# Attention 0 maxima split into bf16 parts by TensorE and ScalarE, with new orders on every engine

## The diff under test

VectorE's stage `nm0` (four short instructions for each of four groups, and the wait after each) is gone, and with it `nparts` and `nrest`. TensorE now turns the fp32 maxima of a group with two matmuls against the fp32 identity; ScalarE copies the result out as bf16, which is part one. TensorE then turns the maxima again into the same bank and subtracts part one (a matmul with the negated bf16 identity), ScalarE copies part two; and a third round gives part three. The three parts of a group lie in one buffer on 8 partitions, two groups at a time, and three DMAs of one row each write them into the stack instead of one of three rows. The plans of TensorE, ScalarE, VectorE and SyncE are all new orders: among other things `fold` comes ahead of `up`, the first lookup (`topl:0`) comes between the maxima 18 and 19 and the second after maximum 25, where both came after maximum 31, and `pick:0` comes ahead of 15 score products where it came ahead of 9. SyncE issues `ones` ahead of the `fold`, `wup` and `wdown` weights, and `tables` behind them.

```diff
 PE_PLAN = """
-    warm:0/0 norm0:0/1 k0:0/2 q0:0/3 up:0/4 up:1/5 up:2/0 fold:0/12 up:3/3 max0:0/4 max0:1/5 max0:2/0 max0:3/1 max0:4/2 down:0/4
-    max0:5/5 downon:0 max0:6/3 max0:7/0 max0:8/1 sim:0/25 v0:0/4 nm0:0/3 max0:9/0 sim:1/25 sc0:0/1 max0:10/3 warm:1/2 max0:11/5
-    sc0:1/0 max0:12/2 table:0/1 max0:13/0 table:1/1 sc0:2/4 warm:2/1 max0:14/1 table:2/4 max0:15/3 sc0:3/5 max0:16/2 max0:17/0
-    pv0:0 warm:3/1 sc0:4/4 max0:18/1 sc0:5/5 max0:19/3 sc0:6/2 max0:20/4 max0:21/0 max0:22/5 max0:23/1 max0:24/3 max0:25/4
-    max0:26/0 max0:27/5 pv0:1 max0:28/1 sc0:7/3 pv0:2 nm0:1/4 table:3/0 table:4/4 sc0:8/0 warm:4/2 max0:29/3 sc0:9/2 max0:30/5
-    pv0:3 table:5/0 max0:31/1 sc0:10/2 warm:5/3 sc0:11/5 pv0:4 warm:6/3 table:6/4 nm0:2/1 turnw:0/3 nm0:3/1 sc0:12/0 pv0:5
-    warm:7/2 sc0:13/5 sc0:14/3 sc0:15/2 pv0:6 sc0:16/0 sc0:17/4 sc0:18/5 sc0:19/3 sc0:20/2 pv0:7 sc0:21/1 sc0:22/0 pv0:8 pv0:9
-    pick:0/4 sc0:23/5 turnw:1/3 pick:1/2 table:7/3 pick:2/4 sc0:24/3 pv0:10 pick:3/1 sc0:25/0 sc0:26/2 pv0:11 warm:8/5 sc0:27/3
-    sc0:28/4 sc0:29/5 warm:9/0 sc0:30/2 sc0:31/1 pv0:12 pv0:13 pick:4/0 pv0:14 pick:5/3 pv0:15 pick:6/4 spread:0/5 spread:1/2
-    spread:2/1 ctx0:0/0 ctx0:1/5 spread:3/2 pick:7/1 mix:0/3 flip0:0/2 mixon:0 proj0:0/4 spread:4/1 flip0:1/0 spread:5/5 proj0:1/2
-    spread:6/1 spread:7/0 mix:1/5 norm1:0/3 mixon:1 query1:0/1 kv1:0/4 turnq:0/2 warm:10/0 max1:0/35 max1:1/01 norm1:1/4 kv1:1/2
-    quant:0/3 nm1:0/5 max1:2/40 max1:3/12 sc1:0/35 sc1:1/40 nm1:1/3 pv1:0 pv1:1 sc1:2/15 sc1:3/24 pv1:2 ctx1:0/0 pv1:3 warm:11/3
-    warm:12/1 ctx1:1/5 flip1:0/2 flip1:1/4 proj1:0/3
+    warm:0/0 norm0:0/1 k0:0/2 q0:0/3 fold:0/45 up:0/0 up:1/1 up:2/2 up:3/3 max0:0/4 max0:1/5 max0:2/0 max0:3/1 down:0/2 max0:4/3
+    downon:0 max0:5/4 max0:6/5 max0:7/0 max0:8/1 sim:0/32 nm0:0/4 sim:1/53 max0:9/0 table:0/2 max0:10/1 max0:11/5 nmb:0 table:1/3
+    nmc:0 sc0:0/2 max0:12/0 warm:1/4 sc0:1/3 table:2/4 warm:2/2 max0:13/2 sc0:2/4 table:3/1 warm:3/5 max0:14/5 max0:15/0 v0:0/2
+    max0:16/1 max0:17/3 max0:18/5 warm:4/4 sc0:3/2 nm0:1/4 pv0:0 nmb:1 max0:19/0 table:4/1 sc0:4/3 nmc:1 max0:20/5 max0:21/2
+    max0:22/4 pv0:1 table:5/1 max0:23/0 warm:5/5 warm:6/5 max0:24/5 sc0:5/3 sc0:6/2 turnw:0/4 nm0:2/0 sc0:7/5 sc0:8/1 nmb:2
+    sc0:9/3 pv0:2 table:6/2 max0:25/5 nmc:2 sc0:10/1 sc0:11/0 pv0:3 max0:26/5 sc0:12/3 pv0:4 warm:7/1 sc0:13/1 pv0:5 sc0:14/0
+    warm:8/3 sc0:15/3 max0:27/2 max0:28/4 max0:29/1 warm:9/5 max0:30/5 turnw:1/0 sc0:16/2 max0:31/3 pv0:6 pick:0/4 sc0:17/0
+    nm0:3/1 sc0:18/2 pv0:7 nmb:3 sc0:19/5 sc0:20/3 sc0:21/0 nmc:3 sc0:22/2 pick:1/1 sc0:23/4 pick:2/5 pv0:8 pick:3/1 sc0:24/5
+    sc0:25/3 pv0:9 table:7/1 sc0:26/0 pv0:10 sc0:27/2 pv0:11 spread:0/4 sc0:28/1 sc0:29/5 pv0:12 spread:1/3 sc0:30/0 pv0:13
+    sc0:31/2 pv0:14 pick:4/1 pv0:15 spread:2/4 pick:5/5 ctx0:0/3 spread:3/0 pick:6/2 pick:7/4 ctx0:1/1 mix:0/5 flip0:0/0 mixon:0
+    flip0:1/2 spread:4/4 spread:5/3 proj0:0/1 spread:6/0 spread:7/2 proj0:1/4 mix:1/3 norm1:0/1 mixon:1 query1:0/5 kv1:0/0
+    max1:0/24 max1:1/13 norm1:1/5 turnq:0/0 warm:10/2 kv1:1/2 nm1:0/4 max1:2/50 max1:3/13 sc1:0/24 sc1:1/50 quant:0/2 nm1:1/1
+    pv1:0 pv1:1 sc1:2/43 sc1:3/50 pv1:2 ctx1:0/2 pv1:3 warm:11/1 warm:12/4 ctx1:1/3 flip1:0/5 flip1:1/0 proj1:0/1
...
 ACT_PLAN = """
-    norm0:0 init:0 k0:0 init:1 q0:0 up:0 up:1 up:2 fold:0 up:3 down:0 sim:0 nm0:0 sim:1 sc0:0 sc0:1 firsts:0 v0:0 firsts:1 sc0:2
-    seconds:0 seconds:1 firsts:2 sc0:3 sc0:4 sc0:5 nm0:1 firsts:3 sc0:6 sc0:7 seconds:2 sc0:8 sc0:9 texp:0 firsts:4 nm0:2
-    seconds:3 firsts:5 seconds:4 sc0:10 sc0:11 turnw:0 seconds:5 sc0:12 firsts:6 sc0:13 texp:1 sc0:14 sc0:15 nm0:3 sc0:16 sc0:17
-    sc0:18 sc0:19 sc0:20 init:2 turnw:1 firsts:7 sc0:21 sc0:22 seconds:6 sc0:23 sc0:24 seconds:7 sc0:25 sc0:26 sc0:27 tanh:0
-    sc0:28 sc0:29 ev0:0 sc0:30 sc0:31 spread:0 ev0:1 spread:1 spread:2 spread:3 flip0:0 tanh:1 spread:4 flip0:1 spread:5 gate:0
-    spread:6 proj0:0 proj0:1 spread:7 norm1:0 gate:1 query1:0 kv1:0 turnq:0 norm1:1 kv1:1 quant:0 sc1:0 sc1:1 sc1:2 sc1:3
-    shrink1:0 ev1:0 sc1:4 sc1:5 sc1:6 sc1:7 own1:0 ev1:1 out1:0 flip1:0 flip1:1
+    init:0 init:1 norm0:0 k0:0 q0:0 fold:0 up:0 up:1 up:2 up:3 down:0 sim:0 nm0:0 sim:1 firsts:0 nmb:0 nmc:0 firsts:1 seconds:0
+    seconds:1 sc0:0 texp:0 firsts:2 firsts:3 sc0:1 sc0:2 v0:0 nm0:1 nmb:1 sc0:3 seconds:2 nmc:1 firsts:4 seconds:3 init:2 sc0:4
+    firsts:5 nm0:2 sc0:5 sc0:6 seconds:4 sc0:7 texp:1 nmb:2 sc0:8 nmc:2 sc0:9 sc0:10 seconds:5 sc0:11 sc0:12 firsts:6 turnw:0
+    sc0:13 sc0:14 sc0:15 turnw:1 sc0:16 nm0:3 sc0:17 nmb:3 sc0:18 nmc:3 sc0:19 sc0:20 tanh:0 sc0:21 sc0:22 sc0:23 firsts:7 sc0:24
+    seconds:6 sc0:25 sc0:26 seconds:7 sc0:27 sc0:28 spread:0 sc0:29 spread:1 sc0:30 sc0:31 ev0:0 ev0:1 spread:2 spread:3 tanh:1
+    flip0:0 flip0:1 gate:0 spread:4 spread:5 proj0:0 spread:6 spread:7 proj0:1 norm1:0 gate:1 query1:0 kv1:0 norm1:1 turnq:0 kv1:1
+    sc1:0 sc1:1 sc1:2 sc1:3 quant:0 shrink1:0 ev1:0 sc1:4 sc1:5 sc1:6 sc1:7 out1:0 own1:0 ev1:1 flip1:0 flip1:1
 """
 DVE_PLAN = """
-    clear:0 zeros:0 norm0:0 splitk:0 splitq:0 hs:0 hs:1 max0:0 max0:1 hs:2 hs:3 max0:2 max0:3 max0:4 max0:5 max0:6 max0:7 nm0:0
-    max0:8 topv:0 max0:9 topv:1 topi:0 topi:1 max0:10 max0:11 max0:12 max0:13 max0:14 max0:15 max0:16 max0:17 max0:18 max0:19
-    max0:20 max0:21 max0:22 max0:23 max0:24 max0:25 max0:26 nm0:1 topp:0 max0:27 max0:28 max0:29 max0:30 topw:0 max0:31 nm0:2
-    nm0:3 topl:0 topp:1 topw:1 lowhot:0 hots:0 topl:1 hots:1 hots:2 onehot:0 pick:0 hots:3 onehot:1 pick:1 gather:0 gather:1
-    pick:2 hots:4 pick:3 gather:2 gather:3 hots:5 weigh:0 lowhot:1 zs:0 hots:6 scale:0 pick:4 scale:1 onehot:2 scale:2 onehot:3
-    scale:3 hots:7 pick:5 gather:4 gather:5 pick:6 pick:7 over0:0 gather:6 gather:7 over0:1 weigh:1 onehot:4 zs:1 onehot:5 scale:4
-    scale:5 onehot:6 scale:6 onehot:7 scale:7 res0:0 norm1:0 round1:0 res0:1 norm1:1 max1:0 max1:1 max1:2 max1:3 lift1:0 max1:4
-    max1:5 max1:6 max1:7 least1:0 lift1:1 shrink1:0 out1:0 over1:0 gated1:0 fin1:0
+    clear:0 zeros:0 norm0:0 splitk:0 splitq:0 hs:0 hs:1 hs:2 max0:0 max0:1 hs:3 max0:2 max0:3 max0:4 max0:5 max0:6 max0:7 max0:8
+    topv:0 topv:1 max0:9 topi:0 topi:1 topp:0 max0:10 max0:11 max0:12 max0:13 topw:0 max0:14 max0:15 max0:16 max0:17 max0:18
+    topl:0 max0:19 max0:20 max0:21 max0:22 max0:23 max0:24 topp:1 max0:25 topw:1 topl:1 max0:26 max0:27 hots:0 max0:28 max0:29
+    max0:30 max0:31 hots:1 lowhot:0 hots:2 pick:0 onehot:0 gather:0 pick:1 hots:3 pick:2 gather:1 gather:2 pick:3 gather:3 weigh:0
+    hots:4 zs:0 scale:0 scale:1 onehot:1 hots:5 scale:2 hots:6 onehot:2 lowhot:1 scale:3 onehot:3 pick:4 hots:7 pick:5 gather:4
+    gather:5 onehot:4 pick:6 pick:7 gather:6 gather:7 over0:0 weigh:1 over0:1 zs:1 onehot:5 scale:4 scale:5 onehot:6 scale:6
+    onehot:7 scale:7 res0:0 norm1:0 round1:0 res0:1 norm1:1 max1:0 max1:1 max1:2 max1:3 lift1:0 max1:4 max1:5 max1:6 max1:7
+    least1:0 lift1:1 out1:0 gated1:0 shrink1:0 over1:0 fin1:0
 """
...
 SP_PLAN = """
-    x:0 group:1 group:5 group:0 group:3 group:2 group:4 partk:0 part:0 part:1 part:2 stackk:0 stackq:0 stackq:1 ones:0 group:6
-    stackq:2 lift0:0 group:8 stackq:3 group:7 lift0:1 lift0:2 highs:0 hots:0 hots:1 lift0:3 hots:2 hots:3 highs:1 hots:4 hots:5
+    x:0 group:0 group:1 ones:0 group:3 group:2 group:4 partk:0 group:5 part:0 part:1 part:2 stackk:0 stackq:0 stackq:1 stackq:2
+    group:6 stackq:3 lift0:0 group:7 group:8 lift0:1 highs:0 hots:0 hots:1 lift0:2 hots:2 highs:1 hots:3 hots:4 lift0:3 hots:5
     hots:6 hots:7 out:0
 """
...
+        negidentb = sb("negidentb", [GROUP_HEADS, GROUP_HEADS], BF16)
...
-        nrest = sb("nrest", [P, TT, H0])
-        nparts = sb("nparts", [P, MAX_GROUPS, TT, PARTS, GROUP_HEADS], BF16)
-        nmaxT = sb("nmaxT", [PARTS * GROUP_HEADS, MAX_GROUPS, S], BF16)
+        nmaxT = sb("nmaxT", [GROUP_HEADS, MAX_GROUPS // 2, PARTS, S], BF16)
         probs = sb("probs", [P, PROBS, TT * S])
...
-                sp.dma_start(stackq[MAX_AT:P, GROUP_HEADS * g:GROUP_HEADS * (g + 1), :], nmaxT[:, g, :]).then_inc(nmax_in[g], 16)
+                for a in range(PARTS):
+                    sp.dma_start(stackq[MAX_AT + a:MAX_AT + a + 1, GROUP_HEADS * g:GROUP_HEADS * (g + 1), :], nmaxT[:, g % (MAX_GROUPS // 2), a, :])\
+                        .then_inc(nmax_in[g], 16)
 
...
@@ -735,12 +736,29 @@
 
             def nm0(g):
 
+                pe.wait_ge(drained["max0"], GROUP_HEADS * (g + 1))
+                bank("nm0", g)
+                maxima_less(g, 0).then_inc(filled["nm0"], 1)
+
+            def nmb(g):
+
                 pe.wait_ge(copied, 2)
-                pe.wait_ge(nparts_ready, g + 1)
-                ps = bank("nm0", g)[:, 0:P].bitcast(BF16)
+                pe.wait_ge(nma_ready, g + 1)
+                maxima_less(g, 1).then_inc(filled["nmb"], 1)
+
+            def nmc(g):
+
+                pe.wait_ge(nmb_ready, g + 1)
+                maxima_less(g, 2).then_inc(filled["nmc"], 1)
+
+            def maxima_less(g, n):
+
```

(45 more changed lines are left out.)

## The program it belongs to

```python
xn = layernorm(x)                                  # x: 4 x 256 x 256
Q = (xn @ wq + bq)   # 32 heads of width 8
K = (xn @ wk + bk)   # 8 key/value groups, each used by 4 heads
V = (xn @ wv + bv)
scores = einsum('bhqd,bhkd->bhqk', Q, K_rep) / sqrt(8)
s = einsum('bhqk,bhkd->bhqd', softmax(scores), V_rep) ... @ wo + bo
# beside it: a product-key feed-forward on xn
h = silu(xn @ W_up.T + b_up) @ W_down.T + b_down
sim = einsum('pbthn,hkpn->pbthk', q(h), keys)      # top 8 of 45, twice, top 8 of 64 sums
z = silu(einsum(h, down_embed[indices]) * softmax(sc))
x = x + s * silu(einsum(z, up_embed[indices]))
# then a second layer: layernorm, a causal attention of 16 heads, an int8 linear layer
```

## Baseline

| what | before |
|---|---|
| median of 3 runs (range) | 161.02 us (160.88 to 161.7) |
| profiled execution, its own time | 161.09 us |
| its span, slowest core (all cores) | 159.3 us (155.5 to 159.3) |
| TensorE busy | 128.0 us, 80% |
| VectorE busy | 117.9 us, 74% |
| ScalarE busy | 65.0 us, 41% |
| GpSimd busy | 25.6 us, 16% |
| VectorE maxima of attention 0, 32 instructions | 19.9 us, 683 ns each |
| chain that ended last, by engine | TensorE 44%, VectorE 29%, DMA 18%, issue 4% |
| granted TensorE clock, mean of this core | 0.968 |

### One profiled run, no edit

One profiled execution on the slowest core, in us unless ns is written; L12 is line 12 of the kernel. 1 busy time (PEld: TensorE's weight loads), 2 busy tenths in 40 slices (PEclk: granted clock), 3 DMA queues, 4 the chain that ended last, 5 costly groups with the idle time before them and its releaser, 6 DMA issues.

```text
span 159.3 us, 3869 instructions; the slowest of 8 cores (155.5 to 159.3 us)
## 1 busy us (share of the span) xinstructions
PE 128.0 (80%) x1518; PEld 90.8 (57%) x1527; DVE 117.9 (74%) x385; ACT 65.0 (41%) x149; POOL 25.6 (16%) x26
## 2 busy tenths in 40 slices
PE   1975994996588779359959878999999899899662
PEld 1764883764344255232349536899898787672231
DVE  5806213999999999997699489999997827755062
ACT  3044763144762084297803916320125105015740
POOL 7040000000491045466000800000000000000000
PEclk9999999999999999965987999999999999999999
DMA  5897359303998100003940990000000000000000
GB/s 146 201 318 225 102 152 299 79 2 139 317 256 328 32 5 0 3 8 74 298 159 6 157 361 16 4 6 0 0 4 4 0 4 0 0 2 0 4 0 33
DMA packets 4675, 14.92 MB, mean 94 GB/s; under 512 B 807, under 2 KB 2375, under 8 KB 4146
## 3 DMA queue, kind: packets, MB, share of 16 engines
q1 hardware_dynamic: 4658, 14.68, 31.4%
HBM read 13.98 MB, written 0.66 MB: 92 GB/s over the span
## 4 chain that ended last, share of the span: by engine, by line
PE 44%; DVE 29%; DMA 18%; issue 4%; SPq 2%; ACT 1%; ACTq 0%; DVEq 0%
DVE nmax L1307 10%; PE turn L691 9%; DMA wup<-w_wup 7%; PE turn L675 6%; PE turn L593 5%; DMA wdown<-scratch_high 4%; DMA scratch_high<-highb 4%; DVE topi L1182 4%; DMA hotT<-scratch_high 3%; PE turn L858 2%; PE turn L664 2%; PE turn L609 2%; DVE top L1176 2%; PE turn L884 2%; DVE picked L1214 2%
## 5 line engine op out<-in xcount | busy, mean ns | idle before, releaser
L1039 ACT ACTIVATE probs<-turn 128x512 f32<-128x512 f32 x40 | 22.3, 605 | 8.4 <-PE turn L884 4.2
L1307 DVE TENSOR_REDUCE nmax<-turn 128x2 f32<-128x512 f32 x32 | 19.9, 683 | 6.1 <-PE turn L733 5.9
L537 POOL TENSOR_TENSOR left<-left,dots 128x512 f32<-128x512 f32 x8 | 10.4, 1305 | 57.8 <-ACT dots L980 57.8
L691 PE MATMUL turn<-up_table,dots 128*128 128x256 f32 x64 | 14.7, 382 | 0.7 <-ACT dots L1005 0.7
L733 PE MATMUL turn<-stackk,stackq 125*128 125x256 bf16 x64 | 10.9, 273 | 4.9 <-issue 2.3
L691 PEld LDWEIGHTS turn<-up_table,dots 128*128 128x128 f32 x64 | 11.8, 190 | 2.2 <-ACT dots L1005 0.8
L767 PE MATMUL outs<-probs,v 128*32 128x256 f32 x128 | 10.9, 421 | 1.7 <-ACT probs L1039 1.7
L543 POOL TENSOR_TENSOR dots<-left,dots 128x512 bf16<-128x512 f32 x8 | 10.6, 1329 | 3.4 <-ACT dots L984 3.4
L1005 ACT ACTIVATE dots<-turn 128x512 f32<-128x512 f32 x8 | 4.8, 597 | 14.4 <-PE turn L675 14.2
L753 PE MATMUL turn<-stackq,stackk 128*128 128x512 bf16 x26 | 9.4, 422 | 1.1 <-DVE picks L1243 0.8
L733 PEld LDWEIGHTS turn<-stackk,stackq 125*128 125x128 bf16 x64 | 5.3, 97 | 8.6 <-issue 3.6
(11 more groups left out here) (207 smaller groups left out, 252.8 us busy)
## 6 DMA issues: line engine op xcount, KB each, us to landing
hotT<-scratch_high SPq DMA_DIRECT2D x7, 512.0 KB, 6.5
up_table<-w_up_table SPq DMA_DIRECT2D x1, 2048.0 KB, 10.2
late<-w_late SPq DMA_DIRECT2D x1, 1728.0 KB, 15.2
stackq<-scratchq SPq DMA_DIRECT2D x4, 288.0 KB
wup<-w_wup SPq DMA_DIRECT2D x1, 1024.0 KB, 10.8
down_table<-w_down_table SPq DMA_DIRECT2D x1, 1024.0 KB, 9.7
hotT<-w_wqf SPq DMA_DIRECT2D x1, 512.0 KB, 6.5
wdown<-w_wdown SPq DMA_DIRECT2D x1, 512.0 KB, 11.5
```

The costliest lines, as they stand in the source:

```text
L537: nc.gpsimd.tensor_tensor(rest, rest, part(n, 0), ALU.subtract).then_inc(left_ready, 1)
L691: ins = mm(turn[turns.bank["mix", t]][:, 0:D], spreads[t][:, k, :, :].rearrange("p u j -> p (u j)"), up_table[:, k, :], start=(k == 0), st ...
L1039: fn(probs[:, at % PROBS, :], ps[:, :], ACT.Exp).then_inc(drained[stage], 1)
L1307: v.tensor_reduce(nmax[:, :, m], ps[:, :].rearrange("p (t k) -> p t k", k=S), AX.X, ALU.max, negate=True)\
```

## On the chip

The edit cost 2.4% of the run time.

The changed kernel is slower: 164.19 us (median of 6 runs, 163.25 to 165.28) against 161.36 us for the kernel before in the same series (median of 6, 160.85 to 164.56). The ratio is 1.0235, with a 95% interval of 1.0167 to 1.0303. A second series gave 163.97 us and a ratio of 1.0259 (1.0179 to 1.034).

What follows compares the result with a forecast made beforehand. VectorE was taken to bound 31 to 62 us and TensorE 104 to 147 us; 3.2 + 1.0 + 1.5 - 1.5 - 0.5 = 3.7 us less gave 157.3 us, with 8 chances in 10 for 154.0 to 161.2 us.

Steps and rivals of the forecast that it cites:

- VectorE is freed of 3.2 us in a stretch that it bounds: From 31 to 62 us, where VectorE sets the pace: removing the split, 0.80 us for each of four groups, saves 3.2 us.
- The fold product ahead of up gives 1.0 us: At the start: the fold product, 1.92 us between the up products, runs while TensorE would wait for weights; 1.0 us saved.
- The earlier lookups give 1.5 us: At the lookups: index DMAs land while VectorE still takes maxima, against a 2.73 us wait before; 1.5 us saved.
- The rounds add 6 us of TensorE work, and 1.5 us of it reaches the end: In the split's rounds: about 6 us of new matmuls, nearly all in TensorE's free time; 1.5 us charged behind the picks.
- Stalls of the rounds cost 0.5 us: Three rounds between two engines in fixed orders cost stalls, with earlier groups' score products lying between; 0.5 us charged.

## Looking back

### Why the prediction was wrong

The forecast was 157.3 us, 3.7 us below the kernel before; the kernel took 164.2 us. The main cause of the slowdown is a meeting of two engines that the new orders made. The lookups and picks come earlier, and the last of the tables that GpSimd works on comes later (it ends at 94 to 97 us, where it ended at 89 to 92 before), and so VectorE's first six scale products run at the same time as GpSimd's last three subtractions. They took 5.34 us in place of 2.11 us, TensorE waited 3.0 us for the one-hot matrix behind them, and then ran at the lower clock. With only that GpSimd work cut short the kernel took 159.2 us, 0.993 of the kernel before, where the changed kernel took 1.024 to 1.026 of it. The second cause is at the start: TensorE now idles ahead of the first maxima, the clock falls to 0.5, and matmuls of zeros in that gap alone took 1.7 us off (162.3 against 164.0 us).

By stretches, as medians of the eight cores of the kernel before and of a second profile of the changed kernel: up to the first maxima product 25.1 and 24.8 us, from there to the first pick (the first gather with one-hot matrices) 52.8 and 52.1, from the first pick to the first mix product (the first one with `up_table`) 28.5 and 33.5, and from there to the end 51.1 and 50.0. So the time is lost between the first pick and the first mix product. With GpSimd's last work cut short that stretch took 29.4 to 29.5 us.

Step by step:

- *VectorE is freed of 3.2 us in a stretch that it bounds.* The four stages went, and where the clock stayed full at the start (with matmuls of zeros in both gaps, on another chip) the first pick came 49.8 us after the first maxima on every core, against 52.8 before. But VectorE's busy time, 117.9 us before, was 118.4 us after: the scale products beside GpSimd took 3.2 us more (11.8 us for all 24 against 8.6 us), which cancels the saving, in a stretch where TensorE waits for them. This step failed. Which engine would be busy beside the moved VectorE work was not asked at all.
- *The fold product ahead of up gives 1.0 us.* Up ended about 2 us earlier (21 to 23 us against 23 to 25), but the first maxima, which need the stacks from their DMAs, started at 22 to 26 us against 25 to 26 us, 0.3 us earlier by the medians of the second profile. Most of the gain turned into idle time of TensorE, and this lowered its clock, for the 1.7 us that the filler gave back.
- *The earlier lookups give 1.5 us.* The 2.73 us wait for an index DMA is gone, and the first spread starts at 88 to 94 us against 97 to 101 us. But the lookups pushed the maxima back: the last one ended at 73 to 79 us against 61 to 64, and the last score product at 97 to 102 us against 90 to 94. The first mix product stands behind them in TensorE's order. In the second profile it starts at 108 to 112 us against 104 to 108 us. Without the meeting on VectorE some 1 us of the delay behind the pick is left: 29.4 us from the first pick to the first mix product with GpSimd's work cut short, 28.5 before.
- *The rounds add 6 us of TensorE work, and 1.5 us of it reaches the end.* They add 9.8 us of busy time, or 8.6 us net. The forecast took two records in 0.38 us for two fp32 matmuls; they were the two records of one, and a pair takes 0.60 us. This term was mis-sized. What it costs at the end is not shown. Without 16 of the 24 fp32 matmuls, and with both gaps filled, the kernel took 161.3 and 161.6 us where the fillers alone are reckoned at 161.1; but 0.9 us was gained behind the first pick, while ahead of it other VectorE steps met GpSimd's subtractions and took up to 2.6 us more.
- *Stalls of the rounds cost 0.5 us.* TensorE waited 3.7 us ahead of the first score product, which needs the first group's maxima; their three DMAs take 2.03 us to issue where the one took 0.80. It started at 40 to 45 us, against 36 to 39 us before, and the clock fell to 0.57 behind the wait. The size was wrong; what it costs at the end was not measured alone.
- *The clock* was in no term. It is the step left out: each of three gaps of 2 to 4 us was paid as a wait and again as slower work behind it. Besides, all cores of the second series ran at 0.81 for a time from 19 to 22 us on, to 26 us on four cores and to 37 us on the other four, with TensorE busy and also with the start filled; with the start filled, the four with the long stretch took some 1.6 us longer from the first maxima to the first pick. In the kernel before two cores show it, for 3.5 us. What sets it off stays open.

The tail from the first mix product is 1.1 us shorter than before (50.0 against 51.1 us), a gain of the new orders that the forecast did not have.

Part of what the meeting costs comes from TensorE's order and its clock, and not from VectorE's delay alone. With the second spread behind the last score products, and the scale products as slow as ever, the stretch from the first pick to the first mix product took 31.6 us in place of 33.5; with matmuls of zeros in TensorE's wait it took 32.5.

### What to carry to other kernels

When an order is changed, list for each moved piece which engines will be busy beside it in its new place: a product of VectorE took 1.5 us in place of 0.42 beside a subtraction of GpSimd, although no semaphore connects the two. An edit elsewhere can make such a meeting too, so read VectorE's busy time in every experiment before its result is believed. Price an idle gap of TensorE like these of 2 to 4 us at its length and, where work that bounds the kernel follows, at the slower work behind it as well; work moved forward into a wait helps only if what comes next is ready too. A kernel whose parts were ordered together is not taken apart by putting one part back: with the new orders and the old split it took 1.037 of the time before, and with the new split in the old orders 175.9 us.

### What the runs showed of the hardware

VectorE's bf16 products of two tensors in SBUF (128x512) took 0.42 us each, and up to 1.5 us each while GpSimd subtracted two tensors in SBUF; with memsets of GpSimd in place of its subtractions they took 0.42 us again. The Trainium skill, page "SBUF — State Buffer", section "SBUF: two separate sides", says that VectorE and GpSimd share one pair of ports under an exclusive lock, which a VectorE operation with two SBUF inputs needs against a GpSimd operation that reads SBUF, and that the loser waits for the whole instruction. The trace agrees: 5.34 us for six beside subtractions, 2.11 us beside memsets. An operation with one input met GpSimd as well: a cast from uint32 to bf16 (128x128) took 1.29 us in the kernel before, at 69.30 us beside a subtraction, and 0.22 us elsewhere.

Eight products with the probabilities took 0.64 us at a granted clock of 1.0 and 1.08 us behind the 3.0 us gap, and 28 matmuls of zeros in that gap kept them at 0.64 us. The Trainium skill, page "TensorE: Matmul & The Clock Gate", section "HAM oscillation — how this bites in real kernels", names idle gaps of TensorE between bursts of matmuls as what sets its clock back. The stretches at 24, 44 and 99 us agree, each behind a gap.

At the start the filler did not do all. With it alone, every core was still granted 0.81 from 19 to 22 us on, four of them to 26 us and four to 37 us, core 2 with TensorE busy for 12.00 of 12 us from 22 to 34 us. With both fillers on another chip no core was, up to 38 us. What lowers the clock there was not found.
